# Attention kernel on one core: transposes back spread over a step, their reader moved to the next step, biased and plain steps regrouped

**Profiler page.** How to read it: one execution, slowest core, us unless ns; L and a number is a source line. 1 busy time by engine, 2 the same in 40 slices (tenths; PEclk the granted TensorE clock), 3 DMA queues, 4 the chain that set the end, 5 groups by cost and what they waited for, 6 DMA issues and landing times.

```text
span 300.0 us, 7011 instructions
## 1 busy us (share of the span) xinstructions
PE 280.4 (93%) x2733; PEld 147.3 (49%) x2733; DVE 235.5 (79%) x527; ACT 195.7 (65%) x375; POOL 96.3 (32%) x148
## 2 busy tenths in 40 slices
PE   8789998979999999999989999999999799999765
PEld 4456754533433443433433433434526666676754
DVE  3766697879999999899899899897303879767873
ACT  1585344868888888898896898898694321224430
POOL 4134111019678120132642863446300010313120
PEclk9999999999999999999999999999999999999997
DMA  7996964912101101101110201200000000000002
GB/s 244 221 298 190 359 208 128 260 40 57 55 2 56 57 8 50 56 27 30 56 47 10 56 23 37 56 0 3 4 0 2 0 0 3 0 1 2 0 0 70
DMA packets 17948, 20.39 MB, mean 68 GB/s; under 512 B 1943, under 2 KB 16859, under 8 KB 17503
## 3 DMA queue, kind: packets, MB, share of 16 engines
q1 hardware_dynamic: 17916, 19.96, 22.2%
HBM read 10.84 MB, written 6.82 MB: 59 GB/s over the span
## 4 chain that ended last, share of the span: by engine, by line
PE 72%; DVE 11%; ACT 8%; SPq 4%; issue 2%; DMA 2%; POOLq 0%; POOL 0%; ACTq 0%; DVEq 0%
PE ps L1159 21%; PE ps L1112 15%; PE ps L1135 6%; PE ps L1063 5%; ACT parts L555 4%; PE ps L1172 3%; PE ps L1121 3%; SPq L269 3%; PE ps L1315 2%; PE ps L1144 2%; PE ps L1250 2%; PE ps L1070 2%; PE ps L1012 2%; DMA stk<-mrow 2%; PE ps L1046 2%
## 5 line engine op out<-in xcount | busy, mean ns | idle before, releaser
L734 DVE TENSOR_REDUCE mneg<-ps 128x1 f32<-128x512 f32 x256 | 159.8, 679 | 19.7 <-PE ps L1121 17.0
L555 ACT ACTIVATE parts<-ps 128x512 f32<-128x512 f32 x256 | 137.5, 592 | 27.6 <-PE ps L1144 15.0
L1135 PE MATMUL ps<-stk 63*128 63x512 bf16 x256 | 87.3, 384 | 1.2 <-ACT kv L535 0.7
L1112 PE MATMUL ps<-stk 60*128 60x512 bf16 x256 | 83.8, 383 | 3.5 <-DMA stk<-mrow 1.6
L1159 PE MATMUL ps<-parts,vb 128*32 128x256 f32 x1024 | 81.0, 391 | 0.2 <-ACT oev L546 0.2
L1112 PEld LDWEIGHTS ps<-stk 60*128 60x128 bf16 x256 | 21.1, 93 | 57.5 <-issue 27.2
L1144 PE MATMUL ps<-cb 64*128 64x128 bf16 x256 | 33.4, 215 | 0.0
L348 POOL CAST mprt<-mneg 128x16 bf16<-128x16 f32 x16 | 3.4, 213 | 92.6 <-DVE mneg L734 69.2
L1121 PE MATMUL ps<-cb 64*128 64x128 bf16 x256 | 32.1, 215 | 0.0
L1159 PEld LDWEIGHTS ps<-parts,vb 128*32 128x32 f32 x1024 | 20.6, 108 | 21.8 <-issue 9.9
L1135 PEld LDWEIGHTS ps<-stk 63*128 63x128 bf16 x256 | 22.4, 93 | 9.0 <-ACT parts L555 4.9
(11 more groups left out here) (162 smaller groups left out, 369.8 us busy)
## 6 DMA issues: line engine op xcount, KB each, us to landing
kv<-kv SPq DMA_DIRECT2D x2, 896.0 KB
stk<-qk_gk SPq DMA_DIRECT2D x16, 96.0 KB, 2.3
stk<-qk_gq SPq DMA_DIRECT2D x16, 96.0 KB, 2.3
stk<-qk_sk SPq DMA_DIRECT2D x16, 96.0 KB, 2.2
stk<-qk_sq SPq DMA_DIRECT2D x16, 96.0 KB, 2.3
stk<-mrow SPq DMA_DIRECT2D x64, 3.0 KB
wc<-pk_c SPq DMA_DIRECT2D x1, 1024.0 KB, 6.3
qk_gk<-parts SPq DMA_DIRECT2D x2, 384.0 KB, 3.7
```

The costliest lines, as they stand in the source:

```text
L555: act.activation(a_buf[:, (4 * n + kt) % A_BUFS, h, :], bank(st_bank(n, kt, pos)), ACT.Exp) \
L734: dve.tensor_reduce(mneg[:, step % 2, r:r + 1], bank(s_bank(step, r)), AX.X, ALU.max, negate=True) \
L1112: ins = pe.matmul(dst, stk[at:at + MROW, u, 1, pair, P * q:P * (q + 1)], stk[at:at + MROW, u, 0, pair, :], start=True, stop=u % 2 == 1)
L1135: ins = pe.matmul(bank(st_bank(step, kt, pos)), stk[at:at + MROW + PARTS, u, 0, pair, P * kt:P * (kt + 1)], stk[at:at + MROW + PARTS, u, 1 ...
```

**Timings so far.**

| what | value |
|---|---|
| median of 3 runs | 301.3 us (299.95 to 304.47) |
| the profiled execution's own time, and its span | 302.2 us, 300.0 us |
| PE busy | 280.4 us (93%) |
| DVE busy | 235.5 us (79%) |
| ACT busy | 195.7 us (65%) |
| chain that ended last | PE 72%, DVE 11%, ACT 8% |

**Reference program.**

```python
def _mha(x, wq, wk, wv, wo, bias):
    q = (x @ wq).reshape(b, s, H, dh)
    k = (x @ wk).reshape(b, s, H, dh)
    v = (x @ wv).reshape(b, s, H, dh)
    scores = jnp.einsum('bqhd,bkhd->bhqk', q, k) / np.sqrt(dh) + bias
    a = jax.nn.softmax(scores, axis=-1)
    o = jnp.einsum('bhqk,bkhd->bqhd', a, v).reshape(b, s, dm)
    return o @ wo
...
grid_bias = -dist
sem_bias = jnp.zeros((s, s), jnp.float32)
o1 = _mha(nx, grid_wq, grid_wk, grid_wv, grid_wo, grid_bias)
o4 = _mha(nx, sem_wq, sem_wk, sem_wv, sem_wo, sem_bias)
```

**Patch.** The kinds of four consecutive steps become biased, plain, plain, biased, in place of biased, plain, biased, plain. The four transposes back of step n go one by one behind the pairs (2, 1), (2, 3), (3, 1) and (3, 3) of that step, and VectorE reads them behind the first two row maxima of the next step, in place of the tenth and eleventh rows of the same one. The last step keeps the old places.

```diff
+KIND = (0, 1, 1, 0)
+BACK_AT = ((2, 1), (2, 3), (3, 1), (3, 3))
...
-                    src = qk_dram[u % 2][side].rearrange("n (p s) d j q -> n s (d j) p q", s=2)
+                    src = qk_dram[KIND[u]][side].rearrange("n (p s) d j q -> n s (d j) p q", s=2)
...
-                               vc[:, u % 2, bg].rearrange("p k (h c) -> p k h c", h=G)).then_inc(v_done[u], 1)
+                               vc[:, KIND[u], bg].rearrange("p k (h c) -> p k h c", h=G)).then_inc(v_done[u], 1)
...
-                    if r == 10:
+                    if n >= 1 and r == 0:
+                        o_inv(n - 1)
+                    if n >= 1 and r == 1:
+                        o_norm(n - 1, KIND[(n - 2) % 4], n // 2)
+                    if n + 1 == STEPS and r == 10:
                         o_inv(n)
-                    if r == 11:
-                        o_norm(n, (n + 1) % 2, (n + 1) // 2)
+                    if n + 1 == STEPS and r == 11:
+                        o_norm(n, KIND[(n - 1) % 4], (n + 1) // 2)
...
-                                start=True, stop=u % 2 == 1)
-                if u % 2 == 1:
+                                start=True, stop=KIND[u] == 1)
+                if KIND[u] == 1:
...
-                if step % 2 == 0:
+                if KIND[step % 4] == 0:
...
-            def o_back(n):
-
-                if n + 1 < STEPS:
-                    pe.wait_ge(sm["mt_evac"], n + 2)
-                else:
-                    pe.wait_ge(sm["o_norm"], n)
-                pe.wait_ge(sm["o_evac"], n + 1)
-                for q in range(QT):
-                    ins = pe.transpose(bank(7)[:, P * q:P * (q + 1)], oev[:, P * q:P * (q + 1)], ident)
-                ins.then_inc(sm["ot_ready"], 1)
+            def o_back(n, q):
+
+                if q == 0:
+                    if n + 1 < STEPS:
+                        pe.wait_ge(sm["mt_evac"], n + 2)
+                    else:
+                        pe.wait_ge(sm["o_norm"], n)
+                    pe.wait_ge(sm["o_evac"], n + 1)
+                ins = pe.transpose(bank(7)[:, P * q:P * (q + 1)], oev[:, P * q:P * (q + 1)], ident)
+                if q == QT - 1:
+                    ins.then_inc(sm["ot_ready"], 1)
...
+            def pair_and_back(n, kt, j):
+
+                score_pair(n, kt, j)
+                if n + 1 < STEPS and (kt, j) in BACK_AT:
+                    o_back(n, BACK_AT.index((kt, j)))
+
             def step(n):
 
                 for kt in range(QT):
...
-                    score_pair(n, kt, 0)
-                    if kt == 2:
-                        o_back(n)
-                    score_pair(n, kt, 1)
+                    pair_and_back(n, kt, 0)
+                    if kt == 2 and n + 1 == STEPS:
+                        for q in range(QT):
+                            o_back(n, q)
+                    pair_and_back(n, kt, 1)
                     if kt == 1:
-                        score_pair(n, kt, 2)
+                        pair_and_back(n, kt, 2)
                     weighted_behind(n, kt, 0)
                     if kt != 1:
-                        score_pair(n, kt, 2)
-                    score_pair(n, kt, 3)
+                        pair_and_back(n, kt, 2)
+                    pair_and_back(n, kt, 3)
                     weighted_behind(n, kt, 1)
...
-    for u in (0, 2):
+    for u in (0, 3):
         stk_c[:BIAS, u, 0] = kside[:, None, :]
```

More of the change, by code:

```diff
@@ L962, in _ @@
             o_inv(STEPS)
-            o_norm(STEPS, 1, B * NG)
+            o_norm(STEPS, KIND[(STEPS - 1) % 4], B * NG)
             early_stats2(0)
@@ L1135, in score_t @@
                 ins = pe.matmul(bank(st_bank(step, kt, pos)), stk[at:at + MROW + PARTS, u, 0, pair, P * kt:P * (kt + 1)],
-                                stk[at:at + MROW + PARTS, u, 1, pair, :], start=True, stop=u % 2 == 1)
-                if u % 2 == 1:
+                                stk[at:at + MROW + PARTS, u, 1, pair, :], start=True, stop=KIND[u] == 1)
+                if KIND[u] == 1:
                     ins.then_inc(sm["st_ready"], 1)
```

**Forecast.** The prediction took TensorE to bound the steps. From 301.3 us before, regrouping would lose under 1 us and spreading save 1.4 us, with the reader free for VectorE: 300.3 us expected, range 296.0 to 304.5.

**Effect.** New time over old: 1.021, so slower.

The changed kernel takes 307.8 us (median of 4 runs, 306.76 to 310.8), against 301.3 us before: a ratio of 1.021 with a 95% interval of 1.014 to 1.028, slower by about 6.4 us. The span of the profiled execution is 306.6 us.

The account below looks back on a forecast made before the run.

Parts of the forecast that it names:

- TensorE bounds the steps: Alternating steps of 11.37 us, TensorE busy throughout, and 10.42 us, with TensorE at 10.33 and VectorE at 10.00.
- Spreading the transposes removes no work: Transposes back, one by one: a pair no longer parted from its neighbour saves about 0.1 us a step, 1.4 in all.
- Regrouping the kinds: One kind of bias product per step: about +0.1 us in four steps, under 1 us over fourteen.
- The group prices of 1.22 and 1.28 us: Groups of two pairs with their weighted half: 1.22 us with bias on score tile alone, 1.28 on transposed tile alone.
- Moving the reader: VectorE's read of the transposes, put in the next step: costs VectorE nothing.
- slight delay of the maxima's transposes: The moved reader may delay the maxima's transposes slightly, as they share its bank; no size given.
- The other side that the prediction named: Single transposes and bias products leave halves idle, late reader holds bank 7: 0.3 us a step and more, 307.5 us; slower by over 2%: 0.07.

**Why the prediction was wrong.**

The main cause of the loss is that a transpose alone on TensorE costs more than one in a burst. Between a pair and a weighted sum a single one took 0.26 us; four in a row took 0.59 us. The change made one burst a step into four singles, 1.04 us in place of 0.59. With the four put back together at the last of the four places, and all else as changed, the kernel took 302.6 us (1.0017 of the time before, 0.9981 to 1.0053) in place of 307.8 us (1.0212): that alone is worth about 0.0195 x 301.6 = 5.9 us, and 6.0 us in the traces. With the transposes in two groups of two it took 304.6 us, in between, at 0.36 us for two. With the order of the kinds as before and the reader moved, the kernel took 306.7 us with the four spread and 302.4 us with the four together in their old place, so there the spreading alone cost 4.3 us.

Point by point:

- That TensorE bounds the steps held: it was busy in 22.64 of 22.71 us of two changed steps, at full granted clock.
- **"Spreading the transposes removes no work" and should save about 1.4 us** is the step that failed. The spreading alone cost 4.3 us. The reasoning counted the products, found them equal, and saw only the pair that the burst had parted (a pair is one score product and one transposed score product, on opposite halves of the rows). That saving has the forecast size: without bias a group with the burst took 1.80 us and one without 1.11, 0.69 us more, of which the burst itself is 0.59. But it is small against the price left out: each time TensorE goes over to a transpose it pays about 0.26 - 0.11 = 0.15 us on top of the 0.11 us that a further transpose in a burst costs. The trace of before already had a burst of 0.59 us for four of 0.27 us each, which overlap; it could have told that a lone one has no second transpose to overlap with.
- What the 0.15 us are: pairs sit on halves of the rows, a transpose on the full array, and a weighted sum on quarters of the columns, so each single transpose adds one change of shape. With each single moved from ahead of a weighted sum to right behind it, it still took 0.26 us to the next pair, so it is not a switch that the weighted sum would have saved. The Trainium skill, in "TensorEngine Tiling (Array Packing)", section "Tiling Modes", states that changing the tiling mode drains the TensorE; the 0.26 against 0.11 us agree with that. In the trace the weight load of a single transpose, 0.14 us, begins together with its product; so does the first load of a burst, while its further loads lie beside products (four loads in 0.42 us of a burst of 0.59). How the 0.15 us divide between a drain and a load that isn't hidden was not separated.
- **Regrouping the kinds** was forecast at under 1 us of loss; alone it cost 1.8 us (1.0059, interval 1.0029 to 1.0089). The direction was right, the size off. The group prices of 1.22 and 1.28 us held only for two pairs in a row. Where a burst parts the pairs, and where key tile 1 leaves a pair alone between two weighted sums, a pair with one kind of bias product took 0.43 us, as with both kinds, against 0.32 us with none.
- **Moving the reader** was called free for VectorE, with a slight delay of the maxima's transposes. Alone it cost about 1.1 us (1.0037, interval 1.0003 to 1.0072), of which the thirteen steps in its trace show nothing (143.1 against 143.0 us). The slight delay was there: in the plain steps the maxima's transposes began 0.14 us later, when the reader had released the bank that both use, and the third pair of key tile 1 came a further 0.09 us later, by its wait for a row maximum. In the changed kernel the bank held nothing up: the maxima's transposes began 0.47 us behind the start of their weighted sum, where it was 0.46. The third pair did come late there: 0.56 and 0.35 us behind the second in the two kinds of step, against 0.33 and 0.21 with the kinds alone regrouped.
- The other side that the prediction named, 307.5 us from single transposes and single bias products that leave halves idle and a late reader that holds the bank, at 0.3 us a step and more, is near what happened (0.49 us a step), with too small a chance. The single transposes were the main cause and the single bias products a lesser one; the bank was neither.

The parts, read from the traces over the thirteen steps in which the changed kernel lost 6.4 us: the kinds alone cost 1.9 us (144.9 against 143.0). The four singles cost 1.04 us a step, where the burst with the pair that it parts takes 0.80 us with these kinds (a group of 2.02 us with it and 1.22 without), about 3.1 us in all, an estimate. Some 1.4 us are left, which fit the later third pair of key tile 1; no run separates them. The parts don't simply add: the reader moved alone cost nothing in these steps, and the spreading cost 4.3 us with the old kinds. With the burst in its last place, where it parts no pair, the kinds and the moved reader together lost only 0.4 us (143.4), so the 6.0 us between that kernel and the changed one are the price of taking this burst apart.

**What to carry to other kernels.**

On a TensorE that is never idle, count how often it goes over to a short run of another shape, and not only the products: four full-array transposes cost 0.59 us in a burst and 1.04 us one by one. Place a burst between groups that change shape anyway, where it parts nothing, in place of spreading it: between two pairs without bias it cost 0.69 us in all, behind the last pair of a group 0.59. Balance between a heavy and a light step is worth only the idle time of the light one, here 0.09 us of 10.42 by the trace.

**What the runs showed of the hardware.**

A lone 128x128 f32 transpose took 0.26 us of TensorE's stream, a second one behind it 0.10 us more and four 0.59 us in all, and the price of the lone one was the same between a pair and a weighted sum as between a weighted sum and a pair. Bias products on one half of the rows are hidden in part behind the next pair's product on the other half (a group of two pairs took 1.11 us without bias, 1.22 with bias on the score tile and 1.34 with both kinds), but only while a next pair follows directly: a lone pair took 0.43 us with one kind of bias, the same as with both, and 0.32 without.
